# A graph network kernel: a ring of 16 indirect transfers that is waited for in halves instead of whole

## What was changed

In both loops a wait stands at every eighth transfer from the sixteenth on, and it covers the eight semaphores of the transfers that are 16 to 9 back. The value waited for is the same, and each semaphore is still waited for before it is raised again. Nothing else is changed.

```diff
+HALF_RING = RING // 2
...
         for c in range(first, end):
-            if c and c % RING == 0:
-                for j in range(RING):
+            if c >= RING and c % HALF_RING == 0:
+                for j in range(c % RING, c % RING + HALF_RING):
                     pool.wait_ge(self.placed[j], c // RING * 16)
...
-        if c and c % RING == 0:
-            for j in range(RING):
+        if c >= RING and c % HALF_RING == 0:
+            for j in range(c % RING, c % RING + HALF_RING):
                 pool.wait_ge(got[j], c // RING * 16)
```

## The computation

```python
def _gat_layer(x, src, dst, ea, W, We, a_s, a_d, a_e, b, g, beta):
    h = x @ W
    e = ea @ We
    alpha = h @ a_s
    alpha = alpha[src] + (h @ a_d)[dst] + e @ a_e
    alpha = jax.nn.leaky_relu(alpha, NEG_SLOPE)
    alpha = _segment_softmax(alpha, dst, N)
    out = jax.ops.segment_sum(h[src] * alpha[:, None], dst, num_segments=N) + b
    mu = out.mean(-1, keepdims=True)
    var = ((out - mu) ** 2).mean(-1, keepdims=True)
    return (out - mu) * jax.lax.rsqrt(var + LN_EPS) * g + beta
...
for l in range(L):
    x = _gat_layer(x, src_f, dst_f, ea_f, W[l], We[l], att_src[l], att_dst[l], att_edge[l], bias[l], ln_gamma[l], ln_beta[l])
```

## Where the time went without the edit

| | us |
|---|---|
| time, median of 3 runs | 5367.84 (5356.57 to 5373.27) |
| span of the profiled execution | 5398.9 |
| GpSimd busy / VectorE busy / TensorE busy | 2893.9 / 3792.3 / 3821.1 |
| source gathers (L2358), 784: busy, idle before | 804.1, 1032.9 |
| of this idle time, until a source gather had landed | 197.9 |
| map scatters (L963), 196: busy, idle before | 195.1, 168.8 |
| of this idle time, until a map scatter had landed | 50.6 |

### One profiled run, no edit

The page is one execution under the profiler, slowest core; times in us unless marked ns, Lnnn a source line. Parts: engine busy times, 40 slices in busy tenths (PEclk is TensorE's granted clock), DMA queues, the critical chain, the costliest instruction groups (busy, mean ns, idle before and its releaser), DMA issues. The chain is left out here.

```text
span 5398.9 us, 104328 instructions
## 1 busy us (share of the span) xinstructions
PE 3821.1 (71%) x23663; PEld 3143.4 (58%) x23663; DVE 3792.3 (70%) x10843; ACT 3176.1 (59%) x11279; POOL 2893.9 (54%) x2759
## 2 busy tenths in 40 slices
PE   6355889566747685768575768678688787977775
PEld 5354778565537453645474545456577676866665
DVE  2575889688849784978596767677567675756666
ACT  2022889577848684868482323356577685655554
POOL 0466766603650463066205867676376564757776
PEclk8698999888979797979676767677799998988777
DMA  8898999556955694578463446555489797872221
GB/s 183 129 301 269 383 362 278 176 148 179 283 175 149 203 283 154 156 229 278 149 184 126 131 129 189 167 158 177 165 282 303 248 305 238 246 189 66 62 66 57
DMA packets 918273, 1074.23 MB, mean 199 GB/s; under 512 B 202780, under 2 KB 565066, under 8 KB 917107
## 3 DMA queue, kind: packets, MB, share of 16 engines
q1 hardware_dynamic: 763570, 890.24, 50.5%
q0 software_dynamic: 90944, 180.06, 13.6%
q10 hardware_dynamic: 63556, 1.81, 1.6%
HBM read 509.54 MB, written 566.14 MB: 199 GB/s over the span
## 5 line engine op out<-in xcount | busy, mean ns | idle before, releaser
L2358 POOL DMA_INDIRECT H<-gat_rows,src_i x784 | 804.1, 1026 | 1032.9 <-POOLq L79 620.9
L1909 POOL DMA_INDIRECT s_G<-sage_rows,src_i x588 | 602.4, 1025 | 369.6 <-issue 161.0
L1695 POOL DMA_INDIRECT r_G<-rel_rows,idx x392 | 441.7, 1127 | 216.8 <-issue 110.2
L1708 PE MATMUL r_t<-r_oh,relv 8*128 8x512 f32 x294 | 227.4, 862 | 217.5 <-issue 77.2
L2547 PE MATMUL p_M<-Wg,p_hT 128*128 128x132 f32 x2352 | 336.6, 287 | 63.1 <-DVE p_res L2604 48.8
L1743 ACT ACTIVATE r_mT<-r_t 128x512 f32<-128x512 f32 x147 | 87.4, 594 | 460.4 <-PE r_t L1711 460.1
L2547 PEld LDWEIGHTS p_M<-Wg,p_hT 128*128 128x128 f32 x2352 | 290.3, 192 | 113.0 <-issue 96.0
L2604 DVE SCALAR_TENSOR_TENSOR p_res<-p_M,p_rr,cg 128x132 f32<-128x132 f32 x1176 | 333.8, 346 | 2.5 <-PE p_M L2547 1.4
L1304 PE MATMUL d_S<-ones,d_sqT 128*128 128x1 f32 x1568 | 224.3, 264 | 144.0 <-DVE d_ve L1449 144.0
L2686 PEld LDWEIGHTS p_pl_p<-Wn,p_pl_h 128*128 128x128 f32 x1568 | 205.9, 198 | 201.8 <-ACT p_pl_h L2780 154.9
L2686 PE MATMUL p_pl_p<-Wn,p_pl_h 128*128 128x128 f32 x1568 | 225.3, 289 | 132.6 <-ACT p_pl_h L2780 132.4
(11 more groups left out here) (482 smaller groups left out, 12286.0 us busy)
## 6 DMA issues: line engine op xcount, KB each, us to landing
gat_rows<-p_res SPq DMA_DIRECT2D x294, 264.0 KB
sage_rows<-p_pl_s SPq DMA_DIRECT2D x294, 256.0 KB
gat_rows<-x_row SPq DMA_DIRECT2D x98, 536.0 KB
gat_rows<-d_res SPq DMA_DIRECT2D x147, 264.0 KB
d_hs<-gat_rows SPq DMA_DIRECT2D x147, 256.0 KB
s_hT<-sage_slots_t SPq DMA_DIRECT2D x147, 256.0 KB
slot_rows<-H SPq DMA_DIRECT2D x49, 544.0 KB, 11.5
x_x<-in_x SPq DMA_DIRECT2D x98, 256.0 KB
```

Of the source, the lines that this page charges most:

```text
L1695: pool.indirect_dma_start(self.G[:, g % 4, k, :], None, table, bass.IndirectOffsetOnAxis(index[:, c:c + 1], 0), bounds_check=bound, oob_is ...
L1708: pe.matmul(pt[:, :], kn.relv[:, l, :], self.oh[:, b.m % self.Y, :], start=True, stop=False)
L1909: pool.indirect_dma_start(self.G[:, g % 4, k, :], None, kn.st[self.l], bass.IndirectOffsetOnAxis(kn.idx[:, c:c + 1], 0), bounds_check=boun ...
L2358: pool.indirect_dma_start(kn.H[:, c, 0:width], None, table, bass.IndirectOffsetOnAxis(index[:, c:c + 1], 0), bounds_check=bound, oob_is_er ...
```

## A guess before measuring

The prediction took the kernel as passes closed by barriers, bounded by whatever ends each pass last; 116 us of tails + 2 for map scatters - 13 for contention = 105 us saved, so 5263 us, range 5240 to 5300.

## On the chip

Change in run time: -2.9%.

The kernel takes 5214.24 us (median, 5207.21 to 5220.18) against 5366.06 us of the kernel before in the same comparison: 151.8 us less, ratio 0.971 with a 95% interval of 0.9692 to 0.9729.

What follows compares the result with a forecast made beforehand.

Steps and rivals of the forecast that it cites:

- The wait would find everything landed: In five passes, the youngest transfer waited for is over 11 us old, landing takes at most 5.9 us, so nothing waits.
- The dense stream would end the passes: In the four passes before attention layers, GpSimd saves 45 us each, more than the 24 to 36 us it works alone.
- The tail: GpSimd working alone after the last dense vector work in the four gather passes: 36, 32, 24, 24 us; 116 us saved.
- The contention of 13 us: Gathers moved under the dense streams take DMA time from them: half of 26 us, so 13 us lost.
- The map scatters, 2 us: First dense pass: scatters wait 50.6 us, but dense work and stores end at the same 482 to 486 us; 2 us gained.
- The strongest way to slower: Denser gathers stretch each dense stream about 15% of 250 us, 38 us; time near 5400 us; chance of slower 0.02.

## Looking back

### Why the prediction was right in its direction and wrong in its size

**What took the time away.** The main cause of the gain is that GpSimd no longer stops at every sixteenth source gather. In the four gather passes p0 to p3 it came last, and the attention part behind each waited for it. With the new wait on the source gathers alone the kernel took 5243.99 us against 5390.45 for the kernel before in the same series, 146.5 us less, and the idle time of VectorE ahead of the four attention parts was 15.1 us, in place of 165.0 before. With 6 of 12 stops a pass left in, 81.6 us were gained, and with twice the stops 129.7 us were lost, in one run. In these two kernels GpSimd again ended all four passes, and the time followed its stops in both directions.

**The wait would find everything landed: right.** The prediction had the youngest transfer waited for over 11 us old and landings of at most 5.9 us. GpSimd's idle time that ended with a landing fell from 197.9 to 23.5 us, 77 times a normal pause of 0.3 us. This is the rule to use: the age of what is waited for, 9 steps of 1.3 us, against the longest landing. The Trainium skill (Perfetto Trace Analysis, section "DMA Instruction — SWDGE (GPSIMD)") says that the profile ends such an instruction when its descriptors have been written, not when the data has moved; the trace agrees, with 1.0 us for the instruction and 2.5 to 5.9 us from issue to landing. This is why a look at GpSimd's busy time shows nothing of the cost that the whole-batch wait laid open.

**The dense stream would end the passes: right for three, not for the first.** The prediction set GpSimd's saving, 45 us a pass, against tails of 24 to 36 us and let the dense side come last everywhere. In p1 to p3 it does. In p0 it does not: VectorE is through at 1014.60 us, and GpSimd's DRAIN (the instruction at the end of its program, ahead of the barrier) ends at 1017.2. By VectorE's idle time GpSimd was 49.7 - 3.7 = 46.0 us late there, as much as its source gathers became shorter by (46.2 us). The error is some 2 us.

**The tail: the step that failed.** The prediction took it from the last vector work to the last gather, 36 + 32 + 24 + 24 = 116 us. That is not where a pass ends. From the start of its last gather GpSimd needs 3.5 to 3.8 us until that has landed and the DRAIN begins, stands in the DRAIN for 8.05 us, and about 1.1 us go by at the barrier: 12.7 to 13.0 us in every pass and every kernel in which GpSimd's last gather came behind the dense side. With the dense side last, 3.6 to 3.7 us go by from VectorE's last dense instruction to the attention part. So the two ends were not measured by the same mark: 12.8 - 3.7 = 9.1 us a pass, 36.6 us over four. With finer readings of the tails (36.7 + 31.0 + 23.8 + 22.2 = 113.7 us) the sum is 150.3 us, which is what the idle time lost. The trace of the kernel before had it at hand: VectorE's idle time ahead of the attention parts is 165.0 us there, of which only the few us of a dense ending (3.7 in the profile after) had to be left, four times over.

**The contention of 13 us: too large.** The prediction let the gathers that move out of the tails take DMA time from the dense streams, at half of a share of 0.22 over 116 us. The four streams took 1376.3 us before and 1375.4 after; with the new wait on the map scatters alone they took 1367.2 us, and with that on the source gathers alone 1376.1. So the cost was between nothing and 9 us, and two kernels with the same gathers differ by 9 us as well. In p0 VectorE was busy for 49.9 of the 50 us from 850 us on, before as after, and its stream took 540.1 to 542.3 us in all six kernels.

**The map scatters, 2 us: not contradicted, and not resolved.** With the new wait on the map scatters alone the kernel took 5391.42 us against 5390.45, ratio 1.0 (0.9988 to 1.0013), so that a gain of 2 us lies within the noise, although the last scatter was issued 50 us sooner in its pass. The prediction's reason, that the dense work and its stores run to the same end as the scatters, left out the same ending as in the gather passes: before, GpSimd's DRAIN of 6.1 us came last in this pass too. That its removal brought nothing visible is not explained: in that run the dense work ended some 4 us later, and in the kernel after some 4 us sooner than before.

**The sum.** Predicted 116 + 2 - 13 = 105 us; by the two profiles 113.7 + 36.6 = 150.3 us of idle time and 0.9 us in the dense streams, and 151.8 measured. The missing ending and the contention erred to the same side. The strongest way to slower, dense streams stretched by 15%, did not come: where they took longer it was by 9 us of 1367, under 1%.

### What to carry to other kernels

A wait for a batch that includes the transfer just issued costs the landing of the youngest at every batch, here 2.7 to 3.8 us over a normal step. Waiting for the older half of the same ring lets no more transfers be in flight at once and cost nothing here, where half a ring lasts longer than the longest landing (11 us against 5.9). Where passes are closed by barriers, price a tail by how long the other engines sat idle before their first instruction of the next pass, not by the last instruction of the engine that was late: its ending (landing, drain, barrier) belongs to the tail. Whether moved transfers collide is to be read from the pass they move into: at DMA shares of 0.9 to 0.96 they cost at most some 9 us in 1376. What they cost where the share is 1.0 already was not settled here.

### What the runs showed of the hardware that was not expected

GpSimd's DRAIN at the end of a pass that issued indirect transfers took 8.05 us although all of them had landed: 8.052 or 8.057 us in p0 (392 transfers) and in p1 to p3 (196), before and after, and 6.096 us behind the 172 scatters of pass x, both when GpSimd was last and when it was done before the others. Behind an attention pass, in which it moves nothing, it took 0.034 us. In the pass of the first 24 scatters, whose program ends without a wait for them, it began while scatters were still being issued and took 8.97 us before and 17.02 after; both times it ended 2.15 us behind the end of the last scatter instruction. What sets the 8.05 us, and whether it could be had under other work, was not tried.
